# A graph layer with its row norm spread over two chunks, a finer last half chunk, and edge loads issued three chunks ahead

## The diff under test

The norm of a tile is cut in two. `begin_rows` (mean and variance) runs at the end of VectorE's chunk; `finish_rows` (after the square root) runs one chunk later, between the halves. ScalarE takes the square root next to that of the edge lengths. `LAG` is 16 in place of 18, so 95 tiles are normalized in the loop and three after it. Those three are loaded by one DMA and normalized step by step together, with one square root. The last chunk's first half is made in two parts and its second in three (before: one and two). SyncE issues the loads of chunk c+3 in its chunk c, ahead of its wait for the sums of chunk c-1. At the end it reads the flags before it writes the last window.

```diff
-LAG = 18
-EARLY = CHUNKS - LAG
+LAG = 16
+EARLY = CHUNKS - LAG - 1
 TAIL = NODE_TILES - EARLY
-END_PARTS = ((0, 8, 2), (8, HALF_V, 2))
+LAST_PARTS = (((0, 8, 1), (8, HALF_V, 2)), ((0, 8, 2), (8, 12, 2), (12, HALF_V, 2)))
...
 # SyncE, chunk
-                if norms:
+                if norms and has_next(at):
                     sp.dma_start(ln_in[b][:, :], node_sum[bass.ds((c - LAG) * P, P), :]).then_inc(ln_loaded[b], 16)
-                if has_next(at, 2):
-                    load_rows(k + 1, b, None if at is None else at + 2)
...
-                if norms:
-                    sp.wait_ge(turn_ln[4], c - LAG + 1)
-                    sp.dma_start(out[bass.ds((c - LAG) * P, P), :], ln_out[b][:, :]).then_inc(ln_saved[b], 16)
+                if norms and from_chunk(at, LAG + 1) and has_next(at):
+                    save_turn(c - LAG - 1, 1 - b)
...
+                if has_next(at, 3):
+                    load_rows(*after(k, b, 3), None if at is None else at + 3)
                 if from_chunk(at, 1):
                     before, window = windows(c - 1, 2)
                     save_window(c - 1, before)
...
+            load_rows(1, 0, 2)
             each_chunk(sp, chunk)
-            save_window(CHUNKS - 1, *windows(CHUNKS - 1, 1))
-            sp.wait_ge(window_saved, 16 * CHUNKS)
-            for b in range(2):
-                sp.wait_ge(left_saved[b], 16 * CHUNKS // 2)
-                sp.wait_ge(ln_saved[b], 16 * EARLY // 2)
-            sp.wait_ge(flag_ready, 1)
+            window, = windows(CHUNKS - 1, 1)
+            save_turn(EARLY - 1, (EARLY - 1) % 2)
+            for half in range(2):
+                sp.wait_ge(left_saved[half], 16 * CHUNKS // 2)
+                sp.wait_ge(ln_saved[half], 16 + 16 * ((EARLY + 1 - half) // 2))
+            sp.wait_ge(flag_ready, 1)
+            flags = [sp.value_load(flag[0:1, i:i + 1], min_val=0, max_val=P) for i in range(2)]
+            save_window(CHUNKS - 1, window)
+            sp.wait_ge(window_saved, 16 * CHUNKS)
...
-            for i in range(TAIL):
-                row = (EARLY + i) * P
-                sp.dma_start(ln_in[i][:, :], node_sum[row:row + P, :]).then_inc(tail_loaded, 16)
+            sp.dma_start(tail_in[:, :, :],
+                         node_sum[EARLY * P:NODE_TILES * P, :].rearrange("(t p) f -> p t f", p=P))\
+              .then_inc(tail_loaded, 16)
...
 # ScalarE, chunk
+                if norms and from_chunk(at, LAG + 1):
+                    deviation(turn_ln, c - LAG - 1)
                 if has_next(at):
                     edge_norms(c + 1)
                     gaussians(c + 1)
...
                     copy_placed(c - 1)
-                if norms:
-                    deviation(turn_ln, c - LAG)
...
 # VectorE, chunk
                 messages(k, b, at, 0)
-                if norms:
-                    turn = 2 * k + b - LAG
-                    dve.wait_ge(ln_loaded[b], 16 * (k - LAG // 2 + 1))
-                    if from_chunk(at, LAG + 2):
-                        dve.wait_ge(ln_saved[b], 16 * (k - LAG // 2))
-                    normalize(ln_in[b], ln_out[b], turn_ln, turn)
                 if at == CHUNKS - 1:
                     add_window(at - 1)
+                elif norms and from_chunk(at, LAG + 1):
+                    finish_turn(k, b)
                 messages(k, b, at, 1)
-                if from_chunk(at, 1) and at != CHUNKS - 1:
-                    add_window(2 * k + b - 1)
+                if at == CHUNKS - 1:
+                    finish_turn(k, b)
+                else:
+                    if norms:
+                        dve.wait_ge(ln_loaded[b], 16 * (k - LAG // 2 + 1))
+                        begin_rows(ln_in[b], turn_ln, 2 * k + b - LAG)
+                    if from_chunk(at, 1):
+                        add_window(2 * k + b - 1)
...
 # VectorE, after the last chunk
-            dve.wait_ge(tail_loaded, 16 * TAIL)
             for i in range(TAIL):
-                normalize(ln_in[i], ln_out[i], tail_ln, i)
+                nc.vector.bn_stats(tail_stat[:, i, :], tail_in[:, i, :]).then_inc(stats, 1)
+            dve.wait_ge(stats, TAIL)
+            for i in range(TAIL):
+                nc.vector.bn_aggr(tail_mv[:, i, :], tail_stat[:, i, :]).then_inc(stats, 1)
+            dve.wait_ge(stats, 2 * TAIL)
+            nc.vector.tensor_scalar(tail_var[:, :], tail_mv[:, :, 1], 1e-5, None, ALU.add).then_inc(variance, 1)
+            dve.wait_ge(deviation, 1)
+            nc.vector.reciprocal(tail_rs[:, :], tail_sd[:, :]).then_inc(inverse, 1)
+            dve.wait_ge(inverse, 1)
+            for i in range(TAIL):
+                nc.vector.tensor_scalar(tail_out[:, i, :], tail_in[:, i, :], tail_mv[:, i, 0:1], tail_rs[:, i:i + 1],
+                                        ALU.subtract, ALU.mult).then_inc(result, 1)
```

More of the change, by code:

```diff
@@ L42 @@
 FIRST = 3
-LAG = 18
-EARLY = CHUNKS - LAG
+LAG = 16
+EARLY = CHUNKS - LAG - 1
 TAIL = NODE_TILES - EARLY
-END_PARTS = ((0, 8, 2), (8, HALF_V, 2))
-assert 2 * LAST_B <= HALF_V and CHUNKS % 2 == 0 and NODE_GROUPS % RING == 0 and LAG % 2 == 0
+LAST_PARTS = (((0, 8, 1), (8, HALF_V, 2)), ((0, 8, 2), (8, 12, 2), (12, HALF_V, 2)))
+assert 2 * LAST_B <= 8 and CHUNKS % 2 == 0 and NODE_GROUPS % RING == 0 and LAG % 2 == 0
 def spread(ap, axis, n):
@@ L198, in build @@
         flag = sb("flag", [1, 2], I32)
-        ln_in = [sb(f"ln_in{b}", [P, P]) for b in range(TAIL)]
-        ln_out = [sb(f"ln_out{b}", [P, P]) for b in range(TAIL)]
+        ln_in = [sb(f"ln_in{b}", [P, P]) for b in range(2)]
+        ln_out = [sb(f"ln_out{b}", [P, P]) for b in range(2)]
+        tail_in = sb("tail_in", [P, TAIL, P])
+        tail_out = sb("tail_out", [P, TAIL, P])
+        tail_stat = sb("tail_stat", [P, TAIL, 6])
+        tail_mv = sb("tail_mv", [P, TAIL, 2])
+        tail_var = sb("tail_var", [P, TAIL])
+        tail_sd = sb("tail_sd", [P, TAIL])
+        tail_rs = sb("tail_rs", [P, TAIL])
         ln_stat = sb("ln_stat", [P, 6])
@@ L268, in build @@
         unit_ready = sem("unit_ready")
-        end_gathered = sem("end_gathered")
+        end_gathered = [sem(f"end_gathered{i}") for i in range(len(LAST_PARTS[1]) - 1)]
         rows_free = sem("rows_free")
@@ L320, in each_chunk @@
                 body(k, 1, None, False)
-            with eng.Fori(LAG // 2, CHUNKS // 2 - 2) as k:
+            for c in range(LAG, LAG + 2):
+                body(c // 2, c % 2, c, True)
+            with eng.Fori(LAG // 2 + 1, CHUNKS // 2 - 2) as k:
                 body(k, 0, None, True)
@@ L508, in save_window, with save_turn @@
                 sp.dma_start(window, new_sum[:, :]).then_inc(window_saved, 16)
+            def save_turn(turn, half):
+                sp.wait_ge(turn_ln[4], turn + 1)
+                sp.dma_start(out[bass.ds(turn * P, P), :], ln_out[half][:, :]).then_inc(ln_saved[half], 16)
             def chunk(k, b, at, norms):
                 c = 2 * k + b
-                if norms:
+                if norms and has_next(at):
                     sp.dma_start(ln_in[b][:, :], node_sum[bass.ds((c - LAG) * P, P), :]).then_inc(ln_loaded[b], 16)
-                if has_next(at, 2):
-                    load_rows(k + 1, b, None if at is None else at + 2)
                 if b == 0 and stages_next(at):
@@ L544, in chunk @@
                 sp.dma_start(old_sum[:, :], window).then_inc(window_read, 16)
+            for half in range(2):
+                sp.sem_inc(ln_saved[half], 16)
+            load_rows(1, 0, 2)
             each_chunk(sp, chunk)
-            save_window(CHUNKS - 1, *windows(CHUNKS - 1, 1))
-            sp.wait_ge(window_saved, 16 * CHUNKS)
-            for b in range(2):
-                sp.wait_ge(left_saved[b], 16 * CHUNKS // 2)
-                sp.wait_ge(ln_saved[b], 16 * EARLY // 2)
-            sp.wait_ge(flag_ready, 1)
-            with sp.If(sp.value_load(flag[0:1, 0:1], min_val=0, max_val=P) > 0):
+            window, = windows(CHUNKS - 1, 1)
+            save_turn(EARLY - 1, (EARLY - 1) % 2)
+            for half in range(2):
+                sp.wait_ge(left_saved[half], 16 * CHUNKS // 2)
[3 more added lines that the diff above has]
+            save_window(CHUNKS - 1, window)
+            sp.wait_ge(window_saved, 16 * CHUNKS)
+            with sp.If(flags[0] > 0):
                 with sp.Fori(0, EDGE_TILES) as i:
@@ L567, in _ @@
                     sp.sem_inc(tile_done, 1)
-            with sp.If(sp.value_load(flag[0:1, 1:2], min_val=0, max_val=P) > 0):
+            with sp.If(flags[1] > 0):
                 with sp.Fori(0, EARLY) as i:
@@ L583, in _ @@
                 sp.wait_ge(tail_ln[4], i + 1)
-                sp.dma_start(out[row:row + n, :], ln_out[i][0:n, :]).then_inc(tail_saved, 16)
+                sp.dma_start(out[row:row + n, :], tail_out[0:n, i, :]).then_inc(tail_saved, 16)
             sp.wait_ge(tail_saved, 16 * TAIL)
@@ L644, in chunk @@
                             continue
-                        at_end = at == CHUNKS - 1 and h == 1 and v - HALF_V >= END_PARTS[1][0]
```

(57 more changed lines are left out.)

## What the kernel has to compute

```python
rhat = edge_vec / (norm(edge_vec) + 1e-12);  Y1 = sqrt(3) * rhat
emb  = radial_embedding(edge_length)                  # 8 centers
h = silu(emb @ w0 + b0);  h = silu(h @ w1 + b1)        # 64 wide
w = (h @ w2 + b2).reshape(-1, 4, 32)
ss, vv = xs[senders], xv[senders]                     # a gather of projected node rows
m0 = w[:, 0] * ss
m1 = w[:, 1][:, :, None] * ss[:, :, None] * Y1[:, None, :]
m2 = w[:, 2][:, :, None] * vv
m3 = w[:, 3] * (einsum('emc,ec->em', vv, Y1) / sqrt(3))
msg = segment_sum(messages, receivers, num_segments=12500)
x = layernorm(x + (msg @ W_out) / scale)              # over the 128 features of a node
```

## The kernel as it stood

| | before |
|---|---|
| median of 3 runs | 3920.26 us |
| the profiled execution, its own time | 3910.85 us |
| its span in the trace | 3909.0 us |
| POOL busy | 2901.5 us, 74% |
| PE (matmul) busy, mean granted clock | 3108.4 us, 80%, 0.913 |
| DVE busy | 2667.0 us, 68% |
| ACT busy | 1550.6 us, 40% |
| POOL in the stretch 2000 to 3000 us | 801 gathers, 755.33 us busy |
| VectorE's idle time ahead of the norm's first instruction, waiting for its rows | 169.9 us in 90 waits |
| ScalarE's idle time ahead of the norm's square root | 560.8 us, 556.2 of it for the variance |

### Profiler output for the unedited kernel

The page is one execution under the profiler, slowest core; times in us unless marked ns, Lnnn a source line. Parts: engine busy times, 40 slices in busy tenths (PEclk is TensorE's granted clock), DMA queues, the critical chain, the costliest instruction groups (busy, mean ns, idle before and its releaser), DMA issues. The chain is left out here.

```text
span 3909.0 us, 71837 instructions
## 1 busy us (share of the span) xinstructions
PE 3108.4 (80%) x15640; PEld 2042.2 (52%) x15640; DVE 2667.0 (68%) x6636; ACT 1550.6 (40%) x2561; POOL 2901.5 (74%) x3088
## 2 busy tenths in 40 slices
PE   7887878787888778778777878787787878778877
PEld 6555555455555455555555555555555555555554
DVE  5766666666767676676666766766676776767667
ACT  3333333334443444343434434434344444434343
POOL 5677777777777777777777777777777777777775
PEclk9999999898989898898998998998898998989899
DMA  8122222222222222222222222222222222222222
GB/s 241 50 61 61 60 60 61 65 64 63 64 64 64 64 65 61 64 65 65 64 64 62 65 64 65 64 64 62 64 64 64 65 64 64 63 64 64 65 65 54
DMA packets 264542, 263.93 MB, mean 68 GB/s; under 512 B 117925, under 2 KB 215236, under 8 KB 264372
## 3 DMA queue, kind: packets, MB, share of 16 engines
q0 software_dynamic: 98272, 201.46, 20.0%
q1 hardware_dynamic: 151586, 55.16, 5.7%
q10 hardware_dynamic: 14642, 6.85, 0.6%
HBM read 241.36 MB, written 28.21 MB: 69 GB/s over the span
## 5 line engine op out<-in xcount | busy, mean ns | idle before, releaser
L646 POOL DMA_INDIRECT rows<-projected,idx x3001 | 2832.5, 944 | 934.3 <-issue 902.1
L795 PE MATMUL win_ps<-msg,one_hot 128*64 128x256 f32 x6250 | 860.9, 410 | 0.0
L998 ACT ACTIVATE h<-hid_ps,bias 128x448 f32<-128x448 f32 x896 | 555.4, 632 | 702.9 <-PE hid_ps L755 379.2
L774 PE MATMUL w_ps<-w_diag,h 128*128 128x256 f32 x3136 | 811.3, 379 | 0.0
L1309 DVE TENSOR_TENSOR msg<-w_ps,rows 128x256 f32<-128x256 f32 (+1 forms) x896 | 344.4, 384 | 642.1 <-PE w_ps L774 642.1
L755 PE MATMUL hid_ps<-h,w_diag 128*128 128x448 f32 x896 | 533.8, 683 | 304.6 <-ACT h L998 304.5
L751 PE MATMUL hid_ps<-emb,w_groups 128*128 128x224 f32 x1792 | 520.8, 461 | 308.5 <-DVE emb L1227 306.7
L795 PEld LDWEIGHTS win_ps<-msg,one_hot 128*64 128x64 f32 x6250 | 421.1, 144 | 554.7 <-issue 417.1
L751 PEld LDWEIGHTS hid_ps<-emb,w_groups 128*128 128x128 f32 x1792 | 433.8, 252 | 403.9 <-issue 336.2
L774 PEld LDWEIGHTS w_ps<-w_diag,h 128*128 128x128 f32 x3136 | 580.1, 191 | 107.4
L1311 DVE TENSOR_TENSOR msg<-w_ps,rows 128x384 f32<-128x384 f32 (+1 forms) x896 | 445.8, 498 | 0.0
(11 more groups left out here) (140 smaller groups left out, 2522.6 us busy)
## 6 DMA issues: line engine op xcount, KB each, us to landing
stage<-projected SPq DMA_DIRECT2D x6048, 0.5 KB
rows<-projected,idx POOLq DMA_INDIRECT x3001, 2.7
stage<-projected ACTq DMA_DIRECT2D x864, 0.5 KB
old_sum<-node_sum SPq DMA_DIRECT2D x112, 64.0 KB
node_sum<-new_sum SPq DMA_DIRECT2D x112, 64.0 KB
ln_in<-node_sum SPq DMA_DIRECT2D x98, 64.0 KB, 1.9
node_sum<-in_x SPq DMA_DIRECT2D x1, 6250.0 KB, 22.5
out_nodes<-ln_out SPq DMA_DIRECT2D x97, 64.0 KB
```

What stands on the lines that cost most here:

```text
L646: pool.indirect_dma_start(rows[b][h][:, v - h * HALF_V, :], None, rows_of[:, :], bass.IndirectOffsetOnAxis(ap=column[:, v:v + 1], axis=0))\
L774: last = nc.tensor.matmul(bank[:, 2 * P * j:2 * P * (j + 1)], h2[b][:, t * P:(t + 1) * P], w2_diag[:, :], start=False, stop=j == len(pairs ...
L795: last = nc.tensor.matmul(win_ps[s * WINDOW:(s + 1) * WINDOW, 0:MSG], one_hot[b][:, v, :], msg[h][:, v - h * HALF_V, 0:MSG], start=v < 2, ...
L998: nc.scalar.activation(to[:, i * HCOL:(i + 1) * HCOL], hid_ps[n % 2][:, 0:HCOL], ACT.Silu, bias=bias01[:, layer:layer + 1]).then_inc(hid_c ...
```

## A guess before measuring

The prediction took POOL (GpSimd), issuing gathers, to bound the loop, so only the end would shorten: 2.5 + 0.7 + 0.7 + 2.7 = 6.6 us, taking 3910.9 to 3904.3 us. It predicted 3904 us, range 3892 to 3917.

## Measured

The kernel needs nearly the same time, 0.23% less.

| | before | after |
|---|---|---|
| median of 20 runs each | 3912.02 us | 3904.31 us |
| lowest and highest | 3906.59, 3925.94 | 3902.14, 3908.66 |
| ratio of the times, 95% interval | | 0.9977 (0.9970 to 0.9984) |
| span of the profiled execution | 3909.0 us | 3903.4 us |
| VectorE waiting for gathered rows ahead of a half | 2.6 us | 601.3 us |

The kernel became 0.23% faster, which is 6 to 12 us by the interval. The median of before is 3912.02 us over 20 runs, where the first three gave 3920.26.

What follows compares the result with a forecast made beforehand.

Steps and rivals of the forecast that it cites:

- GpSimd bounds the loop, and shorter waits elsewhere give nothing: Loop: gathers cost GpSimd 68.7 us a pair of chunks, other engines 68.3 us, so shortening their loop gives nothing.
- the 0.4 us by which GpSimd was said to bind: Loop: GpSimd's gathers take only about 0.4 us a pair of chunks longer than the other engines' loop.
- two table loads a chunk go: ScalarE's loop: two table loads a chunk disappear, shortening the other engines' loop but not the gathers.
- The sum of the end: Behind the last gather: four savings together take 6.6 us off an end of 30 us.
- up to the last window's write: Last chunk: no norm between the last halves, and smaller parts, save about 2.5 us before the last window is written.
- the flags read early: End, between the last window's write and the loads: 3.1 us becomes about 2.3, saving 0.7 us.
- one load in place of four: End, loading the last norm's rows: issue falls from 1.77 to about 0.45 us; less a longer transfer, 0.7 us saved.
- the joint norm: End: three tiles normed together take about 3.5 us in place of 6.2, saving 2.7 us.
- slower runs of before are runs in which the other engines fell behind: Loop: the 17 us spread may come from this; added slack would help slower runs more, keeping the median at 3904 us.
- The way to end slower: VectorE's chunk end: statistics ahead of the window's add make a pair 69.7 us, total about 3962 us; slower chance 0.05.

## Looking back

### Why the prediction was right, and which of its steps were not

The prediction was 3904 us with a range of 3892 to 3917; the measured median was 3904.31, against 3912.02 before, a ratio of 0.9977 (0.9970 to 0.9984).

**The main cause of the gain is the shorter end behind the last gather.** In the profiled executions that end fell from 30.80 to 24.17 us, 6.6 us. With only the end changed and the old loop kept, the kernel took 3904.89 us against 3909.92, ratio 0.9984 (0.9975 to 0.9993), and its end was 24.22 us; with only the loop changed, 3909.56 us, ratio 0.9999 (0.9990 to 1.0008). The loop itself took GpSimd 3729.2 us before and 3728.7 after, from chunk 3's first gather to the last. By the ratio the whole gain is 6 to 12 us, so the 6.6 us lies inside it; anything above that is not explained.

**That GpSimd bounds the loop, and shorter waits elsewhere give nothing: right.** The forecast was that a pair of chunks costs GpSimd 68.7 us in gathers and the other engines 68.3 us. After the change a pair took 68.68 us and the gathers were the same, 944 ns and 0.30 us between them. Before it, a pair took 68.75 us over 90 chunks and up to 69.9 over twelve, and GpSimd waited 41 times in the loop for VectorE's list of senders, 13 us in all and mostly in place of its usual 0.30 us. So the two were nearly even, and the 0.4 us by which GpSimd was said to bind holds for the one stretch it was read from. The Trainium skill ("Perfetto Trace Analysis", section DMA Instruction — SWDGE (GPSIMD)) says that a profiled GpSimd DMA ends when the descriptors are generated and not when the data has moved; the traces agree, as a gather shows 0.94 us and its rows land 2.5 to 2.7 us after issue (medians). With two of 14 gathers of each half left out, the kernel before gained only 9 us (3900.47 us), because its other engines take 68.26 us a pair; with the same gathers left out the changed kernel took 3674.21 us and 64.85 us a pair. The change thus shortened the other engines' pace by 3.4 us a pair. With all gathers this shows only as moved waits: VectorE waits 601 us for gathered rows in place of 3, but 188 us in place of 642 for TensorE's edge weights.

**That two table loads a chunk go: right, and worth nothing here.** ScalarE's table loads fell from 525 to 339, two for each of 93 chunks, at 1283 ns each, and it is busy 231.5 us less. The loop took as long as before; whether the loads have a part in the 3.4 us a pair that show with fewer gathers was not taken apart. The Trainium skill ("ScalarE: Activation LUTs", section What ACT_TABLE_LOAD costs) gives the same 1283 ns.

**The sum of the end: right in total, wrong in its terms.** The forecast was 2.5 us up to the last window's write, 0.7 for the flags read early, 0.7 for one load in place of four and 2.7 for the joint norm, 6.6 us in all. Measured were 1.74, 0.99, 0.68 and 3.67, less 0.45 behind the last scaled row, which the forecast left out: again 6.6 us. That the errors cancel is luck. The term for the joint norm was too small by 1.0 us, and the first was too large: it counted the removal of the norm from between the last halves, and in these traces that was worth nothing. From TensorE's first matmul of the last half's window sums to the write of the last window 11.0 us passed with the norm there or not, and with the last half in two parts or three. In the kernel before the change, that matmul started while VectorE still had the norm in hand (first VectorE, then TensorE):

```profile
3882.67 0.29 DVE L1356 BATCH_NORM_STATS2 ln_stat<-ln_in 128x6 f32<-128x128 f32 x1
...
3884.21 0.28 DVE L1328 TENSOR_TENSOR new_sum<-upd_ps,old_sum 128x128 f32<-128x128 f32 x1
```

```profile
3883.54 3.23 PE L795 MATMUL win_ps<-msg,one_hot 128*64 128x256 f32 x20
```

In the changed kernel VectorE stands 2.19 us for TensorE where the norm had been:

```profile
3882.82 3.23 PE L813 MATMUL win_ps<-msg,one_hot 128*64 128x256 f32 x20
3882.93 0.29 DVE L1349 TENSOR_TENSOR new_sum<-upd_ps,old_sum 128x128 f32<-128x128 f32 x1 [2.19 <-PE upd_ps L834]
```

The 1.74 us come from ahead of that matmul. VectorE began the last chunk's first half 4.28 us ahead of the last gather before, without a wait, so it came to these rows late, and 5.59 us ahead of it after. With only the loop changed, and the old parts, it began 5.73 us ahead of it and the stretch was 1.44 us shorter. With only the end changed it was 6.21 us, and the stretch 2.36 us shorter. So either half of the change can bring this part, and the two do not add up.

**That slower runs of before are runs in which the other engines fell behind: this step is not borne out.** It rested on three runs that spread over 17 us, and kept the median's forecast near 3904. The kernel with the old loop and the changed end lay within 4.5 us, with no more slack in its loop than before. In the kernel with the changed loop alone, which has the slack, the slowest of eleven runs, 3914.80 us, is the profiled one: its gathers took 947 ns in place of 944, which made 5.6 us from chunk 3 to the last, with no wait for the other engines in that stretch. So at least this run was long by GpSimd's own pace; what moves that pace is open. Open is the spread of before as well: its 20 runs lay within 19.4 us where 20 of the changed kernel lay within 6.5, and later 20 of its 21 within 14.0 where the changed loop alone lay within 7.7. The clock does not tell these runs apart: one of 3920.83 us had a granted clock of 0.913, inside the 0.902 to 0.919 of the others. The forecast for the median came out by luck: it counted from the profiled run of 3910.85 us, and the median of before over 20 runs turned out at 3912.02 and not at the 3920.26 of the first three.

**The way to end slower did not occur.** It was that the statistics, now ahead of the window's add, lengthen the other engines' loop to 69.7 us a pair. The loop got shorter. (The time named for it does not follow either: 1 us a pair over 48 pairs, on top of 3904, is 3952 us and not 3962.) But a near relative exists. With the split norm and fewer gathers, and the edge loads left in their old place, the other engines took 72.83 us a pair, above GpSimd's 68.7; with the earlier loads alone, on the old norm, they took 69.45. The forecast did not count the earlier loads among what shortens the other engines' loop; by these paces they are what makes the split harmless, though with all gathers this was not run.

### What to carry to other kernels

When one engine issues back to back, take work off the path behind its last instruction first: batching three or four short dependent chains there was worth over 3 us, while a pace of the other engines 3.4 us shorter a pair, over 50 pairs, was worth nothing measurable. To learn how much slack a change made behind a saturated engine, thin out that engine's work in both versions and compare the pace. Two changes that each relieve one of two waits on the same in-order queue may each be useless or harmful alone, so test them together and apart before keeping one.

### What the runs showed of the hardware that was not expected

The mean granted clock fell from 0.913 to 0.893 in the faster kernel. TensorE's busy time rose with it, from 3108.4 to 3174.4 us. VectorE now waits for gathers in the middle of a chunk, TensorE waits for VectorE, and the stretch after that wait runs at half clock. Busy time and granted clock of TensorE in four stretches of the changed kernel (length, busy, clock, DMA share, GB/s):

```profile
2410.00:2412.00 2.00, 2.00 (x12) 1.00 0.36 88
2422.98:2424.89 1.91, 1.91 (x6) 0.50 0.18 46
2428.00:2432.00 4.00, 4.00 (x11) 0.54 0.20 51
2432.40:2435.60 3.20, 3.20 (x29) 1.00 0.29 77
```

and the timeline of the second stretch, where the four products of 1.03 us take 1.91:

```profile
2409.32 1.03 PE L791 MATMUL w_ps<-w_diag,h 128*128 128x256 f32 x4
...
2422.58 0.61 PE L787 MATMUL w_ps<-b_rows,ones_bf 128*128 128x512 bf16 x1 [3.48 <-DVE msg L1336]
...
2422.98 1.91 PE L791 MATMUL w_ps<-w_diag,h 128*128 128x256 f32 x4
```

The clock was at its lower level, 1.2 GHz, after 3.48 us without a matmul, and at 2.4 GHz again from 2432.40 us on, after TensorE had worked through the stretch between. The Trainium skill ("TensorE: Matmul & The Clock Gate", section Part 1: The HAM clock gate) states that TensorE is throttled by default and that activity releases it; these rows agree. In a loop that GpSimd bounds this cost nothing: a pair took 68.70 us over 90 chunks. But the same 3136 products of `w_ps` were busy 938.1 us in place of 811.3, so part of the time that the change took out of the waits went into slower matmuls.

GpSimd's indirect gather is not of one length either: its median was 944 ns in three of the full kernels profiled and 947 in the fourth, and from chunk 3 to the last gather that made 5.6 us, nearly as much as the end gave.
